# Attention scores as two 64-row matmuls into two banks, and a float32 output projection, in a transformer layer kernel

## The diff under test

The scores of a step go as two float32 products, each over 64 of the 128 rows (four heads) and 256 columns, into two banks; the mask is two products over all 128 rows, 256 columns each. Two pairs of banks take turns, so four banks hold scores. The transposed probabilities have one bank instead of two. The projection writes into the bank of the q and o transposes, and multiplies float32 o with float32 Wo in two products; the high and low halves of Wo and of oT are gone. The transposes of q come one step later and behind the transposes of the probabilities, and the last two qkv tiles are both in step 1.

```diff
-        bank = [ctx.enter_context(nc.psum_tensor(f"bank{i}", [P, 512], F32)) for i in range(8)]
+        twins = [ctx.enter_context(nc.psum_tensor(f"twins{i}", [P, 2 * 512], F32)) for i in range(2)]
+        bank = [twin[:, i * 512:(i + 1) * 512] for twin in twins for i in range(2)]
+        bank += [ctx.enter_context(nc.psum_tensor(f"bank{i}", [P, 512], F32)) for i in range(4, 8)]
...
-        def score_bank(k):
-            return bank[k % 2]
-
-        def prT_bank(k):
-            return bank[2 + k % 2]
-
-        pv_bank, oT_bank, wo_bank, sel_bank = bank[4], bank[5], bank[6], bank[7]
+        def score_places(k):
+
+            return twins[k % 2][:, :].rearrange("p (q s n) -> p q s n", q=COPIES, s=2)[:, :, 0, :]
+
+        pv_bank, oT_bank, prT_bank, sel_bank = bank[4], bank[5], bank[6], bank[7]
+        wo_bank = oT_bank
...
-        QT_AT, NORM_LAG, OT_LAG, WO_LAG, LN_LAG = -3, 4, 5, 6, 6
+        QT_AT, NORM_LAG, OT_LAG, WO_LAG, LN_LAG = -2, 4, 5, 6, 6
...
-                    pool.wait_ge(s_wo_hi, 1)
-                    pool.tensor_tensor(wo_lo, wo[:, :, :], wo_hi.bitcast(F32), ALU.subtract).then_inc(s_wo_lo, 1)
...
-                    act.activation(wo_hi, wo[:, :, :], ACT.Copy).then_inc(s_wo_hi, 1)
...
-                    v.tensor_tensor(oT_lo[:, g % 2, :, :], oT_bank[:, 0:D].rearrange("p (c t) -> p c t", c=DC),
-                                    oT[:, g % 2, :, :].bitcast(F32), ALU.subtract).then_inc(s_oTlo, 1)
...
-                mm(score_bank(k)[:, :], maskT[:, b, t * P:(t + 1) * P],
-                   identb[:, :].unsqueeze(1).to_broadcast([P, HH, KS]), start=True, stop=False)
-                mm(score_bank(k)[:, :], qT[:, half, tok(g)], kblk[:, b, half, :, :], start=False, stop=True).then_inc(s_scores, 1)
+                quads = [slice(q * KS, (q + 1) * KS) for q in range(COPIES)]
+                for q in range(COPIES):
+                    mm(score_places(k)[:, q, :], maskT[:, b, t * P:(t + 1) * P],
+                       identb[:, :].unsqueeze(1).to_broadcast([P, QH, KS]), start=True, stop=False)
+                for q, rows in enumerate(quads):
+                    last = mm(score_places(k)[:, q, :], qT[rows, half, tok(g)],
+                              kblk[rows, b, half, q * QH:(q + 1) * QH, :], start=False, stop=True)
+                last.then_inc(s_scores, 1)
...
-                if k >= 2:
-                    pe.wait_ge(s_prT, k - 1)
+                if k == 0:
+                    pe.wait_ge(s_qraw, 2 * G)
+                else:
+                    pe.wait_ge(s_prT, k)
...
                 pe.wait_ge(s_o, g + 1)
                 if g >= 1:
-                    pe.wait_ge(s_oTlo, g)
+                    pe.wait_ge(s_oT, g)
                 pe.wait_ge(s_qT, qT_before(g))
+                if g >= 1:
+                    pe.wait_ge(s_y1, g)
                 two_transposes(oT_bank, o[:, g % 2, :], s_oTp)
...
                 pe.wait_ge(s_oT, g + 1)
-                pe.wait_ge(s_wo_lo, 1)
-                if g >= 1:
-                    pe.wait_ge(s_y1, g)
+                if g == 0:
+                    pe.wait_ge(l_wo, 16)
+                pe.wait_ge(s_qT, min(G, (2 * g + WO_LAG - QT_AT) // 2 + 1))
                 for c in range(DC):
-                    for wh in (wo_hi, wo_lo):
-                        mm(wo_bank[:, 0:D], oT[:, g % 2, c, :], wh[:, c, :], start=c == 0 and wh is wo_hi, stop=False)
-                pe.wait_ge(s_oTlo, g + 1)
-                for c in range(DC):
-                    last = mm(wo_bank[:, 0:D], oT_lo[:, g % 2, c, :], wo_hi[:, c, :], start=False, stop=c == DC - 1)
+                    last = mm(wo_bank[:, 0:D], oT[:, g % 2, c, :], wo[:, c, :], start=c == 0, stop=c == DC - 1)
                 last.then_inc(s_wo, 1)
```

More of the change, by code:

```diff
@@ L35 @@
 HH = H // 2
+QH = HH // COPIES
 NHT = 2 * G
@@ L151, in layer_kernel @@
         o = sb("o", [P, 2, D])
[L152 to L155, removed]
+        oT = sb("oT", [P, 2, DC, P])
         Y1_BUFS = 3
@@ L186, in layer_kernel @@
             qkv qraw qc qs qr qTp qT selp sel kc ks krep kT kblk gatem vblk maskT
-            scores nmax sh pr prTp prT pv rden o oTp oT oTlo wo_hi wo_lo wo y1 st1 mv1 ve1 rs1 nm1 x1 x1Tp x1T x1lo
+            scores nmax sh pr prTp prT pv rden o oTp oT wo y1 st1 mv1 ve1 rs1 nm1 x1 x1Tp x1T x1lo
             gup sil hidf hhi hlo hlo_dve down z2 y2 y2_pool st2 mv2 sd2 rs2 nm2 x2 x2_last stored""".split()
@@ L192, in layer_kernel @@
          s_kblk, s_gatem, s_vblk, s_maskT, s_scores, s_nmax, s_sh, s_pr, s_prTp, s_prT, s_pv, s_rden, s_o,
-         s_oTp, s_oT, s_oTlo, s_wo_hi, s_wo_lo, s_wo, s_y1, s_st1, s_mv1, s_ve1, s_rs1, s_nm1, s_x1, s_x1Tp, s_x1T, s_x1lo, s_gup, s_sil,
+         s_oTp, s_oT, s_wo, s_y1, s_st1, s_mv1, s_ve1, s_rs1, s_nm1, s_x1, s_x1Tp, s_x1T, s_x1lo, s_gup, s_sil,
          s_hidf, s_hhi, s_hlo, s_hlo_dve, s_down, s_z2, s_y2, s_y2_pool, s_st2, s_mv2, s_sd2, s_rs2, s_nm2, s_x2, s_x2_last, s_stored) = (s[n] for n in names)
@@ L201, in qkv_bank @@
         def qkv_bank(g):
-            return (pv_bank, wo_bank)[g % QKV_BANKS]
+            return (pv_bank, prT_bank)[g % QKV_BANKS]
         iota_psum = bank[5][:, D:D + P]
         def own(b):
-            return bank[0][:, 0:NT] if b == 0 else oT_bank[:, D:D + NT]
+            return bank[0][:, 0:NT] if b == 0 else pv_bank[:, 0:NT]
         def after_me(c):
             return order[:, (NT - 1 - c) * P:(NT - 1 - c) * P + L]
-        def score_bank(k):
-            return bank[k % 2]
-        def prT_bank(k):
-            return bank[2 + k % 2]
-        pv_bank, oT_bank, wo_bank, sel_bank = bank[4], bank[5], bank[6], bank[7]
+        def score_places(k):
+            return twins[k % 2][:, :].rearrange("p (q s n) -> p q s n", q=COPIES, s=2)[:, :, 0, :]
+        pv_bank, oT_bank, prT_bank, sel_bank = bank[4], bank[5], bank[6], bank[7]
+        wo_bank = oT_bank
         def tok(g):
@@ L542, in _ @@
             for step in range(STEPS):
[L543 to L547, removed]
+                if step == 1:
+                    take_qkv(G - 2)
+                    take_qkv(G - 1)
                 k = step - PT_LAG
@@ L552, in _ @@
                         act.wait_ge(s_pv, k - 2)
-                    act.activation(prT[:, k % 3, :, :], prT_bank(k)[:, :].rearrange("p (c t) -> p c t", c=PAIRS),
+                    act.activation(prT[:, k % 3, :, :], prT_bank[:, :].rearrange("p (c t) -> p c t", c=PAIRS),
                                    ACT.Copy).then_inc(s_prT, 1)
+                g = tile_at(step, QT_AT)
+                if g is not None and g > 1:
+                    take_qT(g)
                 g = tile_at(step, OT_LAG)
@@ L571, in _ @@
                     take_imp(1)
-                    act.wait_ge(l_wo, 16)
-                    act.activation(wo_hi, wo[:, :, :], ACT.Copy).then_inc(s_wo_hi, 1)
                 if step < GU_PIECES:
@@ L737, in _ @@
                     k = step
-                    sc = score_bank(k)[:, :].rearrange("p (h r) -> p h r", h=HH)
+                    sc = score_places(k).rearrange("p q (h r) -> p q h r", h=QH)
                     dve.wait_ge(s_scores, k + 1)
@@ L741, in _ @@
                         dve.wait_ge(s_sh, k - 2)
-                    v.tensor_reduce(nmax[:, k % 3, :], sc, AX.X, ALU.max, negate=True).then_inc(s_nmax, 1)
+                    peaks = nmax[:, k % 3, :].rearrange("p (q h) -> p q h", q=COPIES)
+                    v.tensor_reduce(peaks, sc, AX.X, ALU.max, negate=True).then_inc(s_nmax, 1)
                     dve.wait_ge(s_nmax, k + 1)
@@ L745, in _ @@
                         dve.wait_ge(s_pr, k - 2)
-                    v.tensor_tensor(sh[:, k % 3, :].rearrange("p (h r) -> p h r", h=HH), sc,
-                                    nmax[:, k % 3, :].unsqueeze(2).to_broadcast([P, HH, KS]), ALU.add).then_inc(s_sh, 1)
+                    v.tensor_tensor(sh[:, k % 3, :].rearrange("p (q h r) -> p q h r", q=COPIES, h=QH), sc,
+                                    peaks.unsqueeze(3).to_broadcast([P, COPIES, QH, KS]), ALU.add).then_inc(s_sh, 1)
                 g = tile_at(step, NORM_LAG)
@@ L918, in qT_mm @@
                 if oT_before(g):
-                    pe.wait_ge(s_oTlo, oT_before(g))
-                if g == 3:
-                    pe.wait_ge(s_impc, NB)
+                    pe.wait_ge(s_oT, oT_before(g))
+                if y1_before(g):
+                    pe.wait_ge(s_y1, y1_before(g))
                 two_transposes(oT_bank, qr[:, g % QR_BUFS, :], s_qTp)
@@ L958, in scores @@
                     pe.wait_ge(s_sh, k - 1)
-                mm(score_bank(k)[:, :], maskT[:, b, t * P:(t + 1) * P],
-                   identb[:, :].unsqueeze(1).to_broadcast([P, HH, KS]), start=True, stop=False)
-                mm(score_bank(k)[:, :], qT[:, half, tok(g)], kblk[:, b, half, :, :], start=False, stop=True).then_inc(s_scores, 1)
+                quads = [slice(q * KS, (q + 1) * KS) for q in range(COPIES)]
[6 more added lines that the diff above has]
+                last.then_inc(s_scores, 1)
```

(33 more changed lines are left out.)

## The program it belongs to

```python
imp = (gelu(x @ W1 + b1) @ W2 + b2)[..., 0]
_, idx = top_k(imp, K_SEL)              # K_SEL = 64
idx = sort(idx)
...
scores = einsum('bhld,bhkd->bhlk', q, k) * SCALE      # 16 heads of 16
causal = idx[:, None, None, :] > arange(Lx)[None, None, :, None]
scores = where(causal, NEG, scores)
attn = softmax(scores, axis=-1)
attn = attn * gate[:, None, None, :]
out = einsum('bhlk,bhkd->bhld', attn, v)
return out.transpose(0, 2, 1, 3).reshape(Bx, Lx, Dx) @ Wo
```

## Where the time went without the edit

| what | value |
|---|---|
| time, median of 3 runs | 113.71 us (113.59 to 114.0) |
| the profiled execution's own time | 113.72 us |
| its span | 112.0 us |
| PE busy | 103.4 us (92%) |
| DVE busy | 80.6 us (72%) |
| ACT busy | 69.1 us (62%) |
| POOL busy | 69.2 us (62%) |
| share of the chain that ended last: PE | 76% |
| mean granted clock of TensorE | 0.993 |

### One profiled run, no edit

One profiled execution on the slowest core, in us unless ns is written; L12 is line 12 of the kernel. 1 busy time (PEld: TensorE's weight loads), 2 busy tenths in 40 slices (PEclk: granted clock), 3 DMA queues, 4 the chain that ended last, 5 costly groups with the idle time before them and its releaser, 6 DMA issues.

```text
span 112.0 us, 2018 instructions
## 1 busy us (share of the span) xinstructions
PE 103.4 (92%) x613; PEld 81.0 (72%) x613; DVE 80.6 (72%) x197; ACT 69.1 (62%) x146; POOL 69.2 (62%) x108
## 2 busy tenths in 40 slices
PE   5968999999999999999999999999979999999910
PEld 2213598666787787978787779998858797899910
DVE  4086665696898699988979796739634776479882
ACT  5005548269987653878687547675564645786870
POOL 7100889958999997999803123313888443699830
PEclk9999999999999999999999999999999999999997
DMA  2999985000000000000000000000000000000244
GB/s 73 225 342 396 411 302 222 0 0 0 6 3 0 0 6 6 0 0 0 0 0 0 6 0 0 0 6 3 0 0 0 0 6 0 0 3 6 96 138 141
DMA packets 3899, 6.71 MB, mean 60 GB/s; under 512 B 1328, under 2 KB 2736, under 8 KB 3632
## 3 DMA queue, kind: packets, MB, share of 16 engines
q1 hardware_dynamic: 3744, 6.43, 16.7%
q10 hardware_dynamic: 144, 0.14, 0.5%
HBM read 5.52 MB, written 1.05 MB: 59 GB/s over the span
## 4 chain that ended last, share of the span: by engine, by line
PE 76%; POOL 6%; DMA 5%; DVE 4%; issue 3%; ACT 3%; POOLq 0%; DVEq 0%; ACTq 0%
PE bank L961 12%; PE bank L984 11%; PE bank L1039 10%; PE bank L1028 9%; PE bank L898 7%; PE bank L968 6%; DMA xT_mem<-xT_dram 5%; PE bank L909 4%; PE bank L874 4%; PE bank L959 3%; PE bank L1005 3%; PE bank L938 2%; PE bank L884 2%; PE bank L1008 1%; POOL hid_hi L398 1%
## 5 line engine op out<-in xcount | busy, mean ns | idle before, releaser
L961 PE MATMUL bank<-kblk,qT 128*128 128x512 f32 x32 | 16.3, 592 | 0.0
L288 DVE SCALAR_TENSOR_TENSOR sh<-bank,early,pr 128x512 f32<-128x512 f32 (+1 forms) x12 | 9.0, 750 | 9.6 <-ACT pr L488 9.6
L984 PE MATMUL bank<-vblk,prT 128*128 128x34 f32 x128 | 15.7, 268 | 0.0
L984 PEld LDWEIGHTS bank<-vblk,prT 128*128 128x128 f32 x128 | 15.6, 192 | 0.2
L488 ACT ACTIVATE pr<-bank,early 128x512 f32<-128x512 f32 (+1 forms) x12 | 8.2, 685 | 9.7 <-PE bank L1039 9.7
L742 DVE TENSOR_REDUCE nmax<-bank 128x8 f32<-128x512 f32 x16 | 11.0, 685 | 3.1 <-PE bank L961 3.1
L553 ACT ACTIVATE prT<-bank 128x512 f32<-128x512 f32 x16 | 9.5, 594 | 5.6 <-PE bank L968 5.5
L968 PEld LDWEIGHTS bank<-const,pr 128*128 128x128 f32 x64 | 7.8, 141 | 6.9 <-issue 6.6
L398 POOL TENSOR_TENSOR hid_lo<-sh,hid_hi 128x512 fp32r<-128x512 f32 x7 | 9.0, 1297 | 6.1 <-ACT hid_hi L494 6.0
L567 ACT ACTIVATE pr<-sh 128x512 f32<-128x512 f32 x16 | 10.0, 627 | 4.5 <-DVE sh L746 4.5
L1028 PE MATMUL bank<-xT_hi,gu_hi 128*128 128x512 f32 x44 | 12.7, 406 | 0.0
(11 more groups left out here) (129 smaller groups left out, 258.8 us busy)
## 6 DMA issues: line engine op xcount, KB each, us to landing
ffn_mem<-gu_dram SPq DMA_DIRECT2D x1, 1408.0 KB, 8.5
xT_mem<-xT_dram SPq DMA_DIRECT2D x2, 512.0 KB, 5.9
xT_mem<-x_dram SPq DMA_DIRECT2D x1, 1024.0 KB, 4.7
out_dram<-ffn_mem SPq DMA_DIRECT2D x8, 128.0 KB, 1.7
ffn_mem<-dw_dram SPq DMA_DIRECT2D x1, 768.0 KB, 9.8
wqkv<-wqkv_dram SPq DMA_DIRECT2D x1, 384.0 KB, 5.8
wo<-wo_dram SPq DMA_DIRECT2D x1, 256.0 KB, 6.6
early<-early_dram ACTq DMA_DIRECT2D x1, 134.5 KB, 2.2
```

The costliest lines, as they stand in the source:

```text
L288: nc.vector.scalar_tensor_tensor(out=hidf[0:rows, n % 3, :], in0=up, scalar=us[0:rows, i:i + 1], in1=sil[0:rows, n % 2, :], op0=ALU.mult, ...
L961: mm(score_bank(k)[:, :], qT[:, half, tok(g)], kblk[:, b, half, :, :], start=False, stop=True).then_inc(s_scores, 1)
L984: last = mm(pv_bank[:, at:at + 2 * (HD + 1)], prT[:, k % 3, j, :], vblk[:, g // NT, kv, :, :], start=True, stop=True)
```

## A guess before measuring

The prediction took the matrix engine to bound the kernel: 113.7 us, less 2.9 for the split scores, plus 0.6 for the projection, nothing for the shared bank, gave 111.4 us, range 108.8 to 115.8.

## On the chip

The edit cost 2.9% of the run time.

The changed kernel takes 116.98 us (median, 116.93 to 117.17), the kernel before 113.65 us beside it (113.4 to 114.0): a ratio of 1.0287, 95% interval 1.0264 to 1.031. It is slower by 3.3 us, where 2.3 us less were forecast.

A forecast was written before the change was run, and what follows sets the result against it.

The forecast's parts named there:

- the gain of the split: Score products: 0.43 us saved less 0.25 for shapes, net 0.18 us a step, 2.9 us over 16 steps.
- TensorE sets the pace: Tile of two steps, 47.20 to 53.30 us: matrix engine busy all 6.10 us; savings on other engines pay nothing directly.
- The shared bank: "I count nothing": Added waits between transposes, projection and their copies have most of a step to pass; counted as nothing.
- The overlap of the two halves: Score products over 64 rows: both array halves stream together, so 0.86 us falls to 0.43.
- The price of the change of shape: Array shape changes twice a step: 0.25 us, 0.06 at the first and 0.20 at the second.
- The projection: Two float32 products take 0.86 us instead of 0.79 for six reduced ones; 0.6 us lost over eight.
- The strongest way to the other side: Score passes issue in order: 0.65 us plus 0.25 for shapes, ending about 115.0 us; chance of slower 0.35.

## Looking back

### Why the prediction was wrong

The main cause of the slowdown is the bank that the projection now shares with the transposes of q and o. With one score product again, putting the projection into a bank of its own, without the waits that come with sharing, took the time from 117.24 to 115.29 us: 1.95 of the 3.4 us that the kernel with one score product lost against the kernel before (113.82 us). The second cause is the float32 projection: alone in the kernel before it raised the time from 113.82 to 114.81 us. The split of the scores, from which the gain was to come, is worth 0.3 us by the medians beside the shared bank: 116.98 us with it and 117.24 without, inside the intervals. The forecast of 111.4 us was 5.6 us too low. Of these, 2.6 are the gain of the split (2.9 forecast, 0.3 come through), about 2.0 the shared bank (put at nothing), 0.4 the projection (0.6 forecast, 1.0 measured); the last 0.6 no run assigns.

- **TensorE sets the pace.** This held for the kernel before, and was then carried over to the kernel after, where it no longer holds: TensorE's share of the chain that ended last fell from 76% to 56%, and between 41.30 and 49.45 us it is idle for 1.6 of 8.15 us.
- **The shared bank: "I count nothing".** This is the step that failed: the bank cost 1.95 us. The argument was that the waits have most of a step to pass and that VectorE has less work. It looked at the engines' busy time, not at where in its queue each awaited copy stands. The projection of step 8 waits for a copy of q that ScalarE makes after an exponential, a sum of low halves (0.87 us) and a copy of probabilities; the exponential waits for VectorE's row maximum, and that stands behind the residual sum and two key blocks (1.28 us). TensorE stood for 1.2 us at once, and before that 0.5 for the residual sum, which the transposes of o now wait for. Two changes that leave the waits but shorten what stands ahead of them show it. Moving one GpSimd instruction, which had delayed VectorE's mask, took the time to 116.02 us; cutting ScalarE's sums to 8 columns took it to 116.26; both together, to 114.85. A late mask alone does no such harm: with the float32 projection alone in the kernel before the mask took 1.26 us instead of 0.48, and with one score product and a bank of its own for the projection 1.66, and TensorE had no gap behind it in either. That TensorE in the kernel before would not have gained from the shorter sums was not tried; its stretch had no gap to close.
- **The overlap of the two halves.** This was right: two of the four passes start together at 49.60 us, within 10 ns, and the other two at 49.92. The Trainium skill (TensorE: Matmul & The Clock Gate, Part 3) says that small-K products at different row groups run side by side; this trace agrees.
- **The price of the change of shape.** That there is a price was right; its size was too small, and this is the second step that failed. 0.25 us a step were taken for going in and out. The pair takes 0.63 us where its side-by-side streaming is half of 0.86, 0.43: 0.20 more. The four transposes behind it take 0.59 instead of 0.44: 0.15 more. Together 0.35, so a step gains 0.08 us and not 0.18, and 16 steps 1.3 us and not 2.9. Of the 0.25, 0.06 were taken for going in, without a working, from the two key transposes of 64 columns over 64 rows that took 0.26 us: in the same trace two transposes of 128 columns took 0.22, so two of 64 would take 0.11, and 0.15 are left for going in. Nor is all of it a change of shape: 0.32 us lie between the starts of the two pairs of passes, 0.1 more than their streaming, and both pairs have the same shape. What these 0.1 us are was not tested. The Trainium skill (TensorEngine Tiling (Array Packing), Key Properties) says that a change of the tiling mode drains the engine; the trace agrees, as the weights of the transposes now begin to load with the transposes (50.23 us) and no longer 0.43 us ahead of them. Even the 1.3 us do not come through. Up to step 6, ahead of the first projection, 16.29 us with two products and 16.60 with one are 0.3 gained. Then the chain runs over VectorE, and step 8 starts at 44.56 us with two products and with one. From step 9 to 15, 19.08 us with two and 19.37 with one leave 0.3. Where the waits were nearly gone (the changed kernel with both delays shortened), a projection that is tied to the copy of q still took 1.10 us and not 0.94, which is the 0.16 us that two split steps save.
- **The projection.** 0.86 us a tile were worked out from the width of the products, 0.94 measured: 0.15 more than the six products before, not 0.07.
- **The strongest way to the other side** supposed that the passes issue in order and take three quarters of 0.86 us. Its 0.65 us are close to the 0.63 measured, but by accident: the passes do start in pairs, and what fills the rest is about 0.1 us added to each pair. With its 0.25 us for the shapes it priced a step at 0.90 us, where the pair and the longer transposes make 0.78. Its 115.0 us lacked the bank.

How much the other parts of the order cost (one bank for the transposed probabilities, q transposed a step later, two qkv tiles in one step) stays open. The kernel with those, the float32 projection, one score product and a bank of its own took 115.29 us, the projection alone in the kernel before 114.81; the intervals overlap. The split without the shared bank was not tried: with four banks of scores, none of the eight is left for the projection.

### What to carry to other kernels

A bank that is shared to make room for a faster matrix step adds a wait for each copy out of it that must be done before the bank is written again; price such a wait by what stands ahead of that copy in its engine's fixed order, instruction by instruction, and not by the engine's free share. Where TensorE had no gap before, a copy that was allowed to be late was free here, and became the pace as soon as a matrix product was tied to it. And a product over half of the rows is priced with what it adds between its passes and to the work behind it: here 0.35 us a step against the 0.43 us that the overlap gave.

### What was not expected of the hardware

- The change of shape shows up in the neighbours: the same four transposes of 128 columns took 0.44 us behind a product over 128 rows and 0.59 us behind products over 64.
- VectorE's mask (512 columns of float32 into bf16) took 0.48 us when it started 0.15 us ahead of GpSimd's subtraction, whose own time was then 1.87 us instead of 1.67; it took 1.88 us when it started 0.08 us behind it, and ended 0.29 us after it. Whichever comes first holds the other up. The Trainium skill (SBUF — State Buffer, Who interferes with whom) says that a tensor_scalar of VectorE can enter a mode in which it uses a pair of ports that it shares with GpSimd, and that the first to issue keeps the pair for its whole instruction; this case's traces agree, by these times. A shift of some 0.2 us between two engines made 1.4 us on one of them, and it came with work taken away from GpSimd: with the float32 projection alone, which spares it the low half of Wo, its piece already started ahead of the mask.
